# Dense expert layer: gate rows spread over the partitions by memory transfers in place of a selector product

## What was changed

The selector products and their constants are gone. The gate rows are copied once to SBUF as they are, stored to a scratch tensor in memory (8 x 512 floats), and eight transfers, each of which reads one row 128 times, put them on all partitions of `gate_rows` (256 KB each). These transfers are issued by the sync engine, with a semaphore for each expert and buffer. The gating product reads `gate_rows` in SBUF in place of the PSUM bank, and the split of the gate into a high and a low part is left out.

```diff
--- before.py
+++ after.py
@@ -1736,8 +1736,8 @@
         rw_f, rw_h, rw_l = sb("rw_f", [P, E]), sb("rw_h", [P, E], F32R), sb("rw_l", [P, E], F32R)
         rb = sb("rb", [P, TPS, E])
         std = sb("std", [P, NT])
-        spread_f = sb("spread_f", [LOW + E, E, P])
-        spread = sb("spread", [LOW + E, E, P], F32R)
+        gate_rows = sb("gate_rows", [P, 2, E, W])
+        gate_scratch = nc.dram_tensor("d_gate_parts", [2, E, W], F32).ap()
         xn = sb("xn", [P, TPS, D])
         xT_h, xT_l = sb("xT_h", [P, 2, W], F32R), sb("xT_l", [P, 2, W], F32R)
         lgT = sb("lgT", [E, W])
@@ -1746,15 +1746,16 @@
         rank, two, wt = sb("rank", [P, TPS, E]), sb("two", [P, TPS, E]), sb("wt", [P, TPS, E])
         den, inv, some, none = sb("den", [P, TPS]), sb("inv", [P, TPS]), sb("some", [P, TPS]), sb("none", [P, TPS])
         gate = sb("gate", [P, TPS, E])
-        gT = sb("gT", [LOW + E, 2, W], F32R)
+        gT = sb("gT", [E, W])
         hid = sb("hid", [P, 2, W])
         prod = sb("prod", [P, 2, W])
         oT = sb("oT", [P, W])
 
-        names = ("agg", "rooted", "newton", "router_loaded", "router_hi", "router_lo", "spread_ready", "loaded", "zeroed", "consts", "w_hi", "w_lo", "stat", "xn_ready", "xt_done", "xT_hi",
-                 "xT_lo", "lgt_done", "lgT_ready", "lg_done", "exp_ready", "rt", "gate_ready", "gt_done", "gT_hi",
-                 "gT_lo", "first_done", "hid_ready", "mid", "prod_ready", "prod_free", "oT_ready", "ot_done", "x_done", "out_stored")
+        names = ("agg", "rooted", "newton", "router_loaded", "router_hi", "router_lo", "loaded", "w_hi", "w_lo", "stat", "xn_ready", "xt_done", "xT_hi",
+                 "xT_lo", "lgt_done", "lgT_ready", "lg_done", "exp_ready", "rt", "gate_ready", "gt_done", "gT_ready",
+                 "gT_stored", "first_done", "hid_ready", "mid", "prod_ready", "prod_free", "oT_ready", "ot_done", "x_done", "out_stored")
         m = {n: ctx.enter_context(nc.semaphore("d_" + n)) for n in names}
+        row_loaded = [[ctx.enter_context(nc.semaphore(f"d_row_loaded{i}_{e}")) for e in range(E)] for i in range(2)]
         ROUTE_PARTS = 4
         RT = 15
 
@@ -1780,15 +1781,22 @@
                     sp.dma_start(w_f[:, at:at + E * D].rearrange("p (e d) -> p e d", e=E),
                                  g.d[src].rearrange("e p d -> p e d")).then_inc(m["loaded"], 16)
 
-            @block.gpsimd
-            def _(pool):
-                pool.memset(spread_f[:], 0.0).then_inc(m["zeroed"], 1)
-                pool.memset(gT[:].bitcast(F32), 0.0).then_inc(m["zeroed"], 1)
-                pool.wait_ge(m["zeroed"], 2)
-                for i, base in enumerate((0, -LOW)):
-                    pool.affine_select(out=spread_f[:], in_=spread_f[:], compare_op=ALU.not_equal, fill=1.0, base=base,
-                                       pattern=[[-1, E], [0, P]], channel_multiplier=1).then_inc(m["consts"], 1)
-                    pool.wait_ge(m["consts"], i + 1)
+                def broadcast_rows(n, par):
+
+                    sp.wait_ge(m["gT_ready"], n + 1)
+                    sp.dma_start(gate_scratch[par], gT[:]).then_inc(m["gT_stored"], 16)
+                    sp.wait_ge(m["gT_stored"], 16 * n + 16)
+                    for e in range(E):
+                        sp.dma_start(gate_rows[:, par, e, :], gate_scratch[par, e].partition_broadcast(P)
+                                     ).then_inc(row_loaded[par][e], 16)
+
+                broadcast_rows(0, 0)
+
+                def body(s, par, first, last):
+                    if not last:
+                        broadcast_rows(s + 1, 1 - par)
+
+                slots(sp, body, lambda: None)
 
             @block.scalar
             def _(act):
@@ -1805,9 +1813,11 @@
                     act.activation(ex[:].rearrange("p t e -> p (t e)"), ps_z[:, 0:TPS * E], ACT.Exp, scale=-1.0
                                    ).then_inc(m["exp_ready"], 1)
 
-                def gate_high(n, par):
+                def gate_copy(n):
                     act.wait_ge(m["gt_done"], n + 1)
-                    act.activation(gT[0:E, par, :], ps_z[0:E, :], ACT.Copy).then_inc(m["gT_hi"], 1)
+                    if since(n, 1):
+                        act.wait_ge(m["gT_stored"], 16 * n)
+                    act.activation(gT[:], ps_z[0:E, :], ACT.Copy).then_inc(m["gT_ready"], 1)
 
                 def hidden(s, u):
                     act.wait_ge(m["first_done"], s * UNITS + u + 1)
@@ -1834,7 +1844,7 @@
                 act.activation(w_h[:], w_f[:, 0:W1], ACT.Copy).then_inc(m["w_hi"], 1)
                 logits_t(0)
                 exps(0)
-                gate_high(0, 0)
+                gate_copy(0)
 
                 def body(s, par, first, last):
                     for u in range(UNITS):
@@ -1851,7 +1861,7 @@
                             if u == 5:
                                 exps(s + 1)
                             if u == 9:
-                                gate_high(s + 1, 1 - par)
+                                gate_copy(s + 1)
 
                 def tail():
                     output_t(NS - 1, 1)
@@ -1925,12 +1935,7 @@
                     dve.wait_ge(m["stat"], 3 * n + 3)
                     dve.tensor_tensor(gate[:], wt[:], two[:], ALU.add).then_inc(m["gate_ready"], 1)
 
-                def gate_low(n, par):
-                    dve.wait_ge(m["gT_hi"], n + 1)
-                    dve.tensor_tensor(gT[LOW:LOW + E, par, :], ps_z[0:E, :], gT[0:E, par, :].bitcast(F32), ALU.subtract
-                                      ).then_inc(m["gT_lo"], 1)
-
-                def gated(s, u):
+                def gated(s, par, u):
 
                     k = s * UNITS + u
                     b = u % 2
@@ -1943,7 +1948,9 @@
                         dve.scalar_tensor_tensor(out=prod[:, b, :], in0=prod[:, b, :], scalar=0.5, in1=ps_a[b][:],
                                                  op0=ALU.mult, op1=ALU.mult).then_inc(m["prod_ready"], 1)
                     else:
-                        dve.tensor_tensor(prod[:, b, :], hid[:, b, :], ps_a[b][:], ALU.mult).then_inc(m["prod_ready"], 1)
+                        dve.wait_ge(row_loaded[par][u - SC], 16 * (s // 2) + 16)
+                        dve.tensor_tensor(prod[:, b, :], hid[:, b, :], gate_rows[:, par, u - SC, :], ALU.mult
+                                          ).then_inc(m["prod_ready"], 1)
 
                 def residual(n):
                     dve.wait_ge(m["ot_done"], n + 1)
@@ -1964,16 +1971,13 @@
                 x_low(0, 0)
                 dve.wait_ge(m["w_hi"], 1)
                 dve.tensor_tensor(w_l[:], w_f[:, 0:W1], w_h[:].bitcast(F32), ALU.subtract).then_inc(m["w_lo"], 1)
-                dve.wait_ge(m["consts"], 2)
-                dve.tensor_copy(spread[:], spread_f[:]).then_inc(m["spread_ready"], 1)
                 for part in range(ROUTE_PARTS):
                     route(0, part)
                 gates(0)
-                gate_low(0, 0)
 
                 def body(s, par, first, last):
                     for u in range(UNITS):
-                        gated(s, u)
+                        gated(s, par, u)
                         if not last:
                             if u == 0:
                                 normalise(s + 1)
@@ -1983,8 +1987,6 @@
                                 route(s + 1, u - 5)
                             if u == 4 + ROUTE_PARTS:
                                 gates(s + 1)
-                            if u == 9:
-                                gate_low(s + 1, 1 - par)
                         if not first and u == 7:
                             residual(s - 1)
 
@@ -2019,12 +2021,10 @@
                     b = u % 2
                     x = (xT_h[:, par, :], xT_l[:, par, :])
                     at = at_sw1 + u * P if u < SC else at_ew1 + (u - SC) * D
-                    product3(pe, ps_h[b][:], w_h[:, at:at + P], w_l[:, at:at + P], *x, True, True)
+                    ins = product3(pe, ps_h[b][:], w_h[:, at:at + P], w_l[:, at:at + P], *x, True, True)
                     if u < SC:
                         at = at_sw3 + u * P
                         ins = product3(pe, ps_a[b][:], w_h[:, at:at + P], w_l[:, at:at + P], *x, True, True)
-                    else:
-                        ins = pe.matmul(ps_a[b][:], spread[:, u - SC, :], gT[:, par, :], start=True, stop=True)
                     ins.then_inc(m["first_done"], 1)
 
                 def second_stage(s, par, u):
@@ -2051,7 +2051,6 @@
                 pe.wait_ge(m["w_lo"], 1)
                 first_stage(0, 0, 0)
                 gate_transposes(0)
-                pe.wait_ge(m["spread_ready"], 1)
 
                 def body(s, par, first, last):
                     for u in range(UNITS):
@@ -2060,14 +2059,12 @@
                         if u + 1 < UNITS or not last:
                             pe.wait_ge(m["prod_ready"], s * UNITS + u)
                         if u + 1 < UNITS:
-                            if u + 1 == SC:
```

(3 more changed lines are left out.)

## What the kernel has to compute

```python
def _L1_ffn_ref(x, router_w, router_bias, sw1, sw3, sw2, ew1, ew2):
    # x: 128 x 64 tokens of 128; H_SHARED 256, H_ROUTED 128, N_EXPERTS 8, TOP_K 2
    xf = x.reshape(-1, C)
    shared_out = jax.nn.silu(xf @ sw1) * (xf @ sw3) @ sw2
    s = jax.nn.sigmoid((xf @ router_w.T).astype(jnp.float32))
    sel_scores = s + router_bias.astype(jnp.float32)
    _, topk_idx = jax.lax.top_k(sel_scores, TOP_K)
    s_sel = jnp.take_along_axis(s, topk_idx, axis=1)
    denom = s_sel.sum(axis=1, keepdims=True)
    gates = jnp.where(denom > 1e-09, s_sel / (denom + 1e-09), 1.0 / TOP_K).astype(x.dtype)
    one_hot = jax.nn.one_hot(topk_idx, N_EXPERTS, dtype=x.dtype)
    comb = jnp.einsum('nke,nk->ne', one_hot, gates)
    h = jax.nn.gelu(jnp.einsum('nd,edh->neh', xf, ew1), approximate=False)
    y = jnp.einsum('neh,ehd->ned', h, ew2)
    routed_out = jnp.einsum('ned,ne->nd', y, comb)
    return (shared_out + routed_out).reshape(B, T, C)
...
x = x + _L1_ffn_ref(_layernorm(x, axis=-1), ...)
```

## Where the time went without the edit

| | |
|---|---|
| time, median of 3 | 1881.9 us (1871.88 to 1885.44) |
| profiled execution | 1888.4 us, span 1886.7 us |
| TensorE busy | 1514.0 us (80%) |
| TensorE weight loads | 1191.7 us (63%) |
| VectorE busy | 1229.9 us (65%) |
| ScalarE busy | 785.9 us (42%) |
| GpSimd busy | 442.3 us (23%) |
| mean granted clock | 0.896 |

### Profiler output for the unedited kernel

One profiled execution on the slowest core, in us unless ns is written; L12 is line 12 of the kernel. 1 busy time (PEld: TensorE's weight loads), 2 busy tenths in 40 slices (PEclk: granted clock), 3 DMA queues, 4 the chain that ended last, 5 costly groups with the idle time before them and its releaser, 6 DMA issues. The chain is left out here.

```text
span 1886.7 us, 54510 instructions
## 1 busy us (share of the span) xinstructions
PE 1514.0 (80%) x20702; PEld 1191.7 (63%) x20703; DVE 1229.9 (65%) x3814; ACT 785.9 (42%) x1451; POOL 442.3 (23%) x457
## 2 busy tenths in 40 slices
PE   5899996679999447777787777777785699999998
PEld 4777775579999436666676666566674355555554
DVE  3777776546666446767686777777765655566654
ACT  3555554233333124444354444444442344444443
POOL 1345545700000253333333333224200000000000
PEclk9999997799999768878788878888887799999999
DMA  2222221452222366555454645455520100000000
GB/s 85 66 78 69 77 77 37 118 66 70 70 70 70 84 110 109 99 90 102 86 102 91 103 86 103 82 100 102 85 45 2 32 6 11 11 11 11 11 11 17
DMA packets 126846, 125.10 MB, mean 66 GB/s; under 512 B 14324, under 2 KB 97268, under 8 KB 126536
## 3 DMA queue, kind: packets, MB, share of 16 engines
q1 hardware_dynamic: 108968, 99.06, 25.6%
q0 software_dynamic: 9248, 19.25, 4.6%
q10 hardware_dynamic: 8448, 4.20, 0.8%
HBM read 79.25 MB, written 43.19 MB: 65 GB/s over the span
## 5 line engine op out<-in xcount | busy, mean ns | idle before, releaser
L2034 PE MATMUL d_bank<-d_prod,d_w_f 128*128 128x512 f32 x320 | 175.0, 629 | 10.6 <-DVE d_prod L1943 9.5
L1535 PEld LDWEIGHTS c_bank<-c_q_ops,c_k_ops 96*128 96x128 bf16 x4096 | 129.5, 99 | 62.6 <-issue 52.2
L1535 PE MATMUL c_bank<-c_q_ops,c_k_ops 96*128 96x16 bf16 x4096 | 130.9, 180 | 38.5 <-issue 38.4
L1426 DVE TENSOR_TENSOR c_att<-c_bank,c_pos 32x64 f32<-32x64 f32 x512 | 127.9, 250 | 47.4 <-PE c_bank L1616 23.6
L1814 ACT ACTIVATE d_hid<-d_bank 128x512 f32<-128x512 f32 x160 | 95.0, 594 | 146.3 <-PE d_bank L2027 127.4
L1269 ACT ACTIVATE c_sc<-c_bank 128x512 f32<-128x512 f32 x128 | 76.4, 597 | 186.0 <-PE c_bank L1544 185.8
L1946 DVE TENSOR_TENSOR d_prod<-d_hid,d_bank 128x512 f32<-128x512 f32 x128 | 87.5, 684 | 96.2 <-ACT d_hid L1814 96.2
L971 PE MATMUL e_bank<-w_w,e_hT 128*128 x1152 | 140.5, 275 | 0.2 <-DVE e_hT L928 0.2
L928 DVE TENSOR_SCALAR e_hT<-e_bank,w_b 128x256 f32<-128x256 f32 x288 | 119.3, 477 | 32.6 <-PE e_bank L48 32.6
L46 PE MATMUL d_bank<-d_xT_h,d_w_h 128*128 128x512 f32 x192 | 140.5, 732 | 0.0
L971 PEld LDWEIGHTS e_bank<-w_w,e_hT 128*128 128x128 f32 x1152 | 135.1, 192 | 0.4 <-issue 0.4
(11 more groups left out here) (353 smaller groups left out, 3706.2 us busy)
## 6 DMA issues: line engine op xcount, KB each, us to landing
c_k_ops<-c_k_parts SPq DMA_DIRECT2D x96, 256.0 KB
c_q_ops<-c_q_parts SPq DMA_DIRECT2D x96, 128.0 KB, 3.7
e_xs<-x_slots SPq DMA_DIRECT2D x72, 128.0 KB, 2.1
y_slots<-e_y SPq DMA_DIRECT2D x72, 128.0 KB, 1.8
c_k_parts<-c_k_p SPq DMA_DIRECT2D x16, 512.0 KB
a_ctx_f<-in_ctxT SPq DMA_DIRECT2D x16, 256.0 KB, 2.9
x<-in_x SPq DMA_DIRECT2D x16, 256.0 KB, 3.1
w_w<-in_w SPq DMA_DIRECT2D x16, 256.0 KB
```

The lines of the kernel that those rows point to most:

```text
L1426: ins = dve.tensor_tensor(att[k * SQ:(k + 1) * SQ, bs, t], out[:, k // 2, :, t], pos[u * SQ:(u + 1) * SQ, :, k, bs].rearrange("p t b -> p ...
L1535: pe.matmul(out[:, b // 2, h, :, b % 2], k_ops[:, par, h, bb * 2 * S:(bb + 1) * 2 * S], q_ops[:, par, h, bb // 2, t0:t0 + QT, bb % 2], sta ...
L2034: pe.matmul(ps_out[par][:], w_f[:, at:at + D], prod[:, b, :], start=u == 0, stop=u == UNITS - 1).then_inc(m["prod_free"], 1)
```

## Forecast, written ahead of the run

The prediction took TensorE to bound the dense layer, busy 97.7 us of 100. From 1881.9 us it took 47 us saved over 16 supertiles and added 3 us for the first broadcast: 1838 us, range 1820 to 1864.

## On the chip

Faster: a run takes 2.4% less time than it did.

The kernel took 1834.45 us (median of 4, 1832.67 to 1836.24) against 1881.45 us before in the same comparison: a ratio of 0.9757, 95% interval 0.9719 to 0.9796, so 47 us less. The profiled execution took 1832.67 us, its span is 1830.9 us, and the mean granted clock was 0.906.

What follows compares the result with a forecast made beforehand.

Steps and rivals of the forecast that it cites:

- The price of a selector: Dense layer, TensorE's stream: each selector product costs about 0.62 us, at most 5.0 us per supertile, 79 us in all.
- What is given back: Each supertile: 2 us return as exposed waits, about 1 for table loads, about 1 for VectorE's routing with the residual.
- The broadcasts: Each supertile: store and first gate row need about 5 us, wanted about 5.5 us after the copy; other rows arrive faster than used.
- The way to a slower kernel that the prediction named: Every supertile: late broadcasts, 2.5 us or more each, make units wait; period 26 us, kernel 1900 us; slower by over 1% 0.07.
- The first supertile: Ahead of the first supertile only, the broadcast's latency is bare and costs about 3 us.
- The sum: Whole kernel: 2.9 us saved in each of 16 supertiles, 47 us, less 3 us for the first broadcast, gives 1838 us.

## Review

### Why the prediction was right, and which of its steps were off

The prediction was 1838 us with a range of 1820 to 1864; the kernel took 1834.45 us. The mechanism was the one forecast: TensorE's stream gets shorter, and part of that comes back as waits. The closeness of the number is in part luck, as three terms of the sum were too large and their errors offset each other. The main cause of the outcome is TensorE's own time: the kernel was bound by TensorE in the dense layer (97.7 us busy in a stretch of 100), the change took 128 narrow selector products out of its stream, and the period of a supertile fell from 24.92 to 22.35 us. With an unread product of the same shape put back into the changed kernel, broadcasts and all, the period was 24.74 us and the time 1876.33 us, level with the kernel before (ratio 1.0001, interval 0.9975 to 1.0027).

**The price of a selector.** The prediction read 0.62 us per selector from the starts around it, 5.0 us per supertile at most. The direction was right and the size too large. From one second-stage product to the next, the eight steps with a selector took 2.68, 2.76, 2.07, 2.52, 2.17, 2.68, 2.07 and 2.18 us before. Without selectors and without waits they would take 2.34, 2.36, 1.55, 2.00, 1.66, 2.00, 1.55 and 1.55: the first five as the changed kernel has them, the next two as the run without table loads has them, and the last an estimate, the 1.55 us of a step with nothing between, where the lowest measured for it was 1.82. That is 4.1 us less, 0.51 for each selector. The term that was mis-sized is the joint behind the second-stage product, the time from its start to the second product of the next first stage. Its 1.19 us, against 1.09 us in the undisturbed stream, was put down to the selector in all eight steps. It stood in five of the eight before, and it also stands without a selector, in three: behind the wait for the gating product (1.19 us in the changed kernel), behind the norm's transposes (1.20) and behind the router's 8-row transposes (1.20). So it gave 0.2 us per supertile and not 0.8. Those 8-row transposes also keep 0.1 us ahead of them, and from the norm's transposes to the next product it is 0.67 us where it was 0.49.

**Why the price was so high.** The prediction did not ask. The selector read 40 of the 128 rows. With zero rows added up to 128, and nothing else changed in the kernel before, its joints (from the product ahead to its start, and from its start to the next product) fell from 0.32 and 0.43 to 0.23 and 0.23 us, the period to 23.20 us and the time to 1845.23 us (ratio 0.9859, 0.9826 to 0.9893). So of the 2.57 us per supertile that the change brought, 1.72 were to be had by the wider shape alone; only the rest needed the product itself to go. In the trace the weights of a 40-row product are loaded together with its start, and not under the product ahead. The Trainium skill's "TensorEngine Tiling (Array Packing)", Key Properties, says that a change of tiling mode drains TensorE. These joints agree in direction; whether it is that drain, no run here separates. In the Trainium skill's "TensorE: Matmul & The Clock Gate", Why this matters for your kernels, it is said of one small product "K=32 single mm = same time as K=128". In a stream of 128-row products that does not hold here for 40 rows: the group's mean was 498 ns against 396 ns with 128 rows, and the measurement decides.

**What is given back.** The prediction put 2.0 us per supertile back, about 1 for the table loads around the exponentials and about 1 for VectorE's routing with the residual. Both are there. Without the table loads the period was 21.03 us, 1.32 less; the kernel before did not gain from the same edit (24.92 us, ratio 0.9994). With the residual on one column in place of 512 the period was 21.92 us, 0.43 less, all but 0.02 of it in the step that has the residual. The two overlap, since a late Gelu also makes VectorE late. With the eight steps free of those waits the supertile would take 20.66 us by this estimate (2.85 and 2.80 for the two steps without a selector, and 15.01 for the eight), so 1.69 us were given back. Both terms, a gain of 5.0 (4.26 by the estimate, 24.92 to 20.66) and 2.0 given back (1.69), were too large, and part of the first error cancelled against the second: the difference was put at 2.9 (2.96 by its own terms) and measured 2.57. The Trainium skill's "ScalarE: Activation LUTs", What ACT_TABLE_LOAD costs, gives about 1283 ns for the load and about 1380 ns more for a drain; the trace has the 1283 ns, but the activation starts 0.01 us behind the load and the load 0.02 us behind the activation ahead, so no such drain stands here.

**The broadcasts.** The prediction had the first row there about 5 us after the gate's copy and wanted at 5.5. The timeline of the changed kernel, from the copy over the store and the issue of the rows to the first gating product by a gate row, and the rows' time from issue to landing:

```profile
1605.61 0.59 ACT L1820 ACTIVATE d_gT<-d_bank 8x512 f32<-8x512 f32 x1 [2.92 <-PE d_bank L2016]
...
1606.22 0.28 SPq L1787 DMA_DIRECT2D d_gate_parts<-d_gT  x1
...
1607.68 3.65 SPq L1790 DMA_DIRECT2D d_gate_rows<-d_gate_parts  x8
...
1611.75 0.69 DVE L1952 TENSOR_TENSOR d_prod<-d_hid,d_gate_rows 128x512 f32<-128x512 f32 x1
...
DMA to landing us min/median/max: 3.0/5.1/6.5
```

The copy ended at 1606.20 us, the store took 1.46 us until the rows were issued, a row landed 3.0 us from issue at the least (5.1 in the median; the 2.3 us of the prediction were those of the output's transfer), and the first gating product by a gate row started 5.55 us after the copy. The rows came in time in every supertile but the last, where two products waited 2.5 us together. With the rows loaded only once the period was 22.27 us, 0.08 less, and the time 1833.94 us, which can't be told from 1834.45. The way to a slower kernel that the prediction named, late rows in every supertile, did not happen, though the margin of the first row is about 1 us at most (4.46 us at the least against 5.55).

**The first supertile.** The prediction charged 3 us for the first broadcast, as bare latency. This step failed: the trace shows no wait for it. The 2.5 us of waits for rows lie in the last supertile only; ahead of the first gating product by a gate row came the two shared units and the norm of the next supertile. From the start of the layer to the first gate transposes both kernels took 18.40 us. From there to the second ones it was 27.68 us before and 23.08 after, 4.60 less where the steady period lost 2.57. In this stretch products of 512 columns in the kernel before still followed each other at 0.43 us at 1487.19 us, 24.1 us into the layer (granted clock 0.55 from 1485 to 1490 us, mostly the lower level, 1.2 GHz); in the changed kernel they did so at 0.23 us from 1474.94 us, 23.2 us into it (granted clock 1.00 from 1474 to 1480 us, the upper level, 2.4 GHz). What this stretch has over the steady period was 2.76 us before, 0.73 after and 2.74 with the 128-row selector, but it was also 0.82 in the kernel before without its table loads, whose steady period is unchanged, and 1.58 in the changed kernel with its rows loaded once. A difference of 2 us thus arises here without the change too, and how much of it the change itself caused stays open.

**The sum.** 15 periods of the layer gave 40.7 us, the last supertile 3.8 us (28.7 to 24.9 us from its gate transposes to the end), 44.5 in all; the medians differ by 47.0 us, and the other 2.5 us are less than the scatter ahead of the layer. The prediction reached its 44 us by other terms: 47 us from 16 supertiles, where the 15 periods and the last supertile gave 44.5, less 3 us for a first broadcast that cost no wait.

### What to carry to other kernels

Read the price of a product from the starts around it, and look at whether its weight load begins under the product ahead: a product of 40 rows between full ones cost about twice its stream here (0.51 us where a full one takes 0.23), and padding it with zero rows was a change of three lines that brought 1.4%. A gain on the engine that binds shortens the steps under which the others' work is hidden, so list for each step what lies between two of its hand-overs on the other engines (table loads, routing, residual). Removing the two table loads was worth nothing before and 1.32 us per supertile after. And where rows spread by transfers replace a product, what counts is the first row's latency against the time from the copy to its first use, not the bytes.

### What was not expected of the hardware

- 40 rows in place of 128 made a product of 512 columns dearer: 0.32 and 0.43 us at its two joints against 0.23 and 0.23. The same 0.1 us shows ahead of the transposes with 8 rows (0.33 us), but not ahead of transposes with 128 rows and 8 columns (0.23 us from 1604.68 to 1604.91 in the kernel with the 128-row selector).
- Tanh and Gelu follow each other without a table load, so a sigmoid by Tanh between Gelus has no load at all; the loads at the exponential and at the Gelu behind it fell from 32 to 2.
- Eight broadcasts of 256 KB, each reading one row of 2 KB 128 times, moved at up to about 400 GB/s in the 10 us view of the DMA (slices of 0.25 us) and cost the period no more than 0.08 us. The lines of that view of the changed kernel, 1700 to 1710 us, are

```profile
DMA  9988889966989999998631000000000000000000
GB/s 352 344 320 328 328 311 262 197 188 188 262 270 352 385 385 385 402 385 320 254 148 74 25 8 0 0 0 0 0 0 0 0 0 0 0 0 0 0 0 0
```
